# Rotary rotation of Q and K in the projection's own PSUM bank, with the cosines multiplied in place

**Profile.** How to read it: one execution, slowest core, us unless ns; L and a number is a source line. 1 busy time by engine, 2 the same in 40 slices (tenths; PEclk the granted TensorE clock), 3 DMA queues, 4 the chain that set the end, 5 groups by cost and what they waited for, 6 DMA issues and landing times.

```text
span 2617.6 us, 33276 instructions; the slowest of 8 cores (2603.5 to 2617.6 us)
## 1 busy us (share of the span) xinstructions
PE 2537.1 (97%) x12182; PEld 1166.1 (45%) x12182; DVE 1080.4 (41%) x1401; ACT 1159.4 (44%) x1319; POOL 74.9 (3%) x115
## 2 busy tenths in 40 slices
PE   5999999999989999999999999999999999999998
PEld 3444444444434444444444444444444444444443
DVE  6458887567654344444423333333331111111111
ACT  4546677755545432233336666666661111111111
POOL 1000000000000000000000000000000000000000
PEclk9999999999989999999999999999999999999999
DMA  7668777576645556455545444444543211222210
GB/s 259 210 197 243 215 246 225 197 230 235 225 160 221 225 182 236 184 208 224 202 159 177 163 172 172 175 173 159 185 161 137 109 53 73 109 109 93 109 65 33
DMA packets 79823, 452.14 MB, mean 173 GB/s; under 512 B 8880, under 2 KB 9008, under 8 KB 43952
## 3 DMA queue, kind: packets, MB, share of 16 engines
q1 hardware_dynamic: 63936, 359.82, 39.9%
q0 software_dynamic: 15728, 90.18, 9.6%
HBM read 393.35 MB, written 56.62 MB: 172 GB/s over the span
## 4 chain that ended last, share of the span: by engine, by line
PE 90%; DMA 3%; DVE 2%; ACT 2%; issue 1%; SPq 0%; ACTq 0%; DVEq 0%; POOLq 0%; POOL 0%
PE psa L697 23%; PE psb L697 22%; PE psb L703 12%; PE psa L703 12%; PE psa L521 9%; PE psa L607 4%; PE psb L607 2%; PE psa L506 2%; DMA arena<-w1s 1%; PE psb L486 1%; DVE arena L979 1%; DMA arena<-x 1%; PE psa L528 1%; ACT arena L757 1%; PE psa L529 1%
## 5 line engine op out<-in xcount | busy, mean ns | idle before, releaser
L697 PE MATMUL psa<-arena 128*128 128x512 bf16 x2880 | 632.5, 380 | 0.0
L697 PE MATMUL psb<-arena 128*128 128x512 bf16 x2752 | 601.5, 379 | 0.0
L697 PEld LDWEIGHTS psa<-arena 128*128 128x128 bf16 x2880 | 282.8, 98 | 342.0 <-issue 4.8
L697 PEld LDWEIGHTS psb<-arena 128*128 128x128 bf16 x2752 | 269.2, 98 | 324.3
L1133 DVE TENSOR_TENSOR arena<-arena 128x2048 bf16<-128x2048 bf16 (+1 forms) x129 | 204.9, 1588 | 424.7 <-ACT arena L877 424.5
L979 DVE BATCH_NORM_STATS2 arena<-arena 128x6 f32<-128x512 f32 x256 | 164.6, 681 | 503.0 <-ACT arena L936 473.4
L874 ACT ACTIVATE arena<-arena 128x2048 bf16<-128x2048 f32 (+1 forms) x132 | 263.3, 1995 | 107.0 <-PE psb L697 49.6
L521 PE MATMUL psa<-arena 128*128 128x512 bf16 x1280 | 308.2, 379 | 0.0
L703 PE MATMUL psa<-arena 128*128 128x512 fp8e4 x1408 | 305.2, 379 | 0.0
L703 PE MATMUL psb<-arena 128*128 128x512 fp8e4 x1408 | 305.2, 379 | 0.0
L906 ACT ACTIVATE arena<-psa 128x512 f32<-128x512 f32 x156 | 92.8, 597 | 470.5 <-DVE arena L1141 264.7
(11 more groups left out here) (104 smaller groups left out, 1615.2 us busy)
## 6 DMA issues: line engine op xcount, KB each, us to landing
arena<-w3s SPq DMA_DIRECT2D x88, 1024.0 KB, 5.0
arena<-w2s SPq DMA_DIRECT2D x60, 1024.0 KB, 7.0
arena<-w1s SPq DMA_DIRECT2D x88, 512.0 KB, 5.2
arena<-w1s SPq DMA_DIRECT2D x44, 1024.0 KB, 5.2
arena<-x POOLq DMA_DIRECT2D x32, 1024.0 KB, 7.1
arena<-w2s SPq DMA_DIRECT2D x56, 512.0 KB, 5.4
hids<-arena POOLq DMA_DIRECT2D x44, 512.0 KB, 6.9
arena<-wqk SPq DMA_DIRECT2D x40, 512.0 KB, 4.8
```

What stands on the lines that cost most here:

```text
L697: mm = pe.matmul(bank(unit_bank(s, tb)), qst[p % 3][:, 128 * d:128 * d + 128], q_all[:, d, 512 * tb:512 * tb + 512], start=(d == 0), stop= ...
```

**Starting point.**

| what | value |
|---|---|
| time, median of 3 runs | 2622.2 us (2619.76 to 2622.54) |
| the profiled execution's own time | 2619.19 us |
| its span on the slowest core | 2617.6 us |
| TensorE busy | 2537.1 us (97%) |
| VectorE busy | 1080.4 us (41%) |
| ScalarE busy | 1159.4 us (44%) |
| TensorE's share of the chain that ended last | 90% |

**Computes.**

```python
x = x + _layernorm(attn(_layernorm(x), Wq, Wk, Wv, Wo))
x = x + _layernorm(ffn(_layernorm(x), w1, w2, w3))
# attn: 16 query heads, 4 key heads, head size 128
q = q * cos + _rotate_half(q) * sin
k = k * cos + _rotate_half(k) * sin
qf = jax.nn.elu(q) + 1.0
kf = jax.nn.elu(k) + 1.0
# causal linear attention
state = state + k_s[..., :, None] * v_s[..., None, :]
z = z + k_s
num = jnp.einsum('bhe,bhed->bhd', q_s, state)
den = jnp.einsum('bhe,bhe->bh', q_s, z)[..., None] + EPS
...
# ffn: each weight is quantized to -1, 0, 1 against gamma
gamma = jnp.mean(jnp.abs(w))
jnp.clip(jnp.round(w / (gamma + EPS)), -1.0, 1.0)
hidden = jax.nn.sigmoid(x1) * x2
```

**Modification.** The projection of unit r accumulates in one of three rotating banks without closing the group. ScalarE copies the bank to bf16 as before, VectorE then multiplies the bank in place by the cosines, and one permutation matmul of the sine product is accumulated on top of it; the exponential and elu read that bank. V uses the same banks in the other order. In units where strips of Wq are cast, no sum of w1 or w2 is taken any more; units 0 to 12 take two sums each in place of one, and the output projection's tiles take their sums in another pattern. The loads of the second to fourth x tile are let go after earlier casts, the first tile is normalized before the statistics of the second, and the last rotation stands behind the first matmuls of the output projection. The strips of w3 for the third sum are asked for two strips earlier. The move of the first threshold leaves VectorE's order as it was.

```diff
@@ -95,9 +95,6 @@
             if strip is not None:
                 put(("u", r), "A", "wq", 2 * strip)
                 put(("u", r), "A", "wq", 2 * strip + 1)
-                gamma(("u", r), "D")
-            elif r < 16:
-                gamma(("u", r), "AD"[r % 2] )
             elif r >= 68:
                 put(("u", r), "A", "wo", 2 * (r - 68))
                 put(("u", r), "A", "wo", 2 * (r - 68) + 1)
@@ -107,7 +104,7 @@
             put(("t", n), "A", "wo", 24 + 2 * n)
             put(("t", n), "A", "wo", 25 + 2 * n)
         for i in range(NT):
-            gamma(("b", i), "ADA" if i % 2 == 0 else "AD")
+            gamma(("b", i), "ADAD" if i < 2 else "ADA")
         assert next(gam, None) is None
 
     def of(self, place, eng):
@@ -154,7 +151,7 @@
     _last[unit_bank(*_u)] = _u
 NG2 = NHC - NW2A
 G2_AT = {p: [NW2A + 2 * p, NW2A + 2 * p + 1] for p in range(NG2 // 2)}
-G3_AT = {p: [k for k in range(3 * (p - 10) // 2, 3 * (p - 9) // 2) if k < NHC] for p in range(10, 40)}
+G3_AT = {p: [k for k in range(3 * (p - 8) // 2, 3 * (p - 7) // 2) if k < NHC] for p in range(8, 40)}
 P_G2, P_G3 = 9, 40
 Q3_AT = {p: [p - 42] for p in range(42, 42 + NHC)}
 
@@ -254,7 +251,7 @@
         ktok = [b16(TMP + 1024 * n, 512) for n in range(2)]
         st = [b16(TMP + 2048 + 512 * n, 256) for n in range(2)]
         qb = [b16(TMP + 3072 + 1024 * n, 512) for n in range(2)]
-        qc, qs = b16(TMP + 5120, 512), b16(TMP + 6144, 512)
+        qs = b16(TMP + 6144, 512)
         ex = b16(TMP + 7168, 512)
         sm = [b16(TMP + 8192 + 1024 * n, 512) for n in range(2)]
         rc = f32(TMP + 10240, 512)
@@ -342,6 +339,7 @@
             return sig[(4 * hc + tb) % 2]
 
         BR = [0, 1, 2, 7, 3, 4]
+        PB = [1, 2, 0]
 
         def parts(t):
             return 4 if t == NT - 1 else 1
@@ -452,7 +450,7 @@
         def _(pool):
             for i in range(NT):
                 if 1 <= i < 4:
-                    pool.wait_ge(r_act, (4, 6, 7)[i - 1])
+                    pool.wait_ge(r_act, (2, 4, 6)[i - 1])
                 after(pool, a_xn, i - 3)
                 pool.dma_start(out=xb[i % 4], in_=x0[128 * i:128 * i + 128, :]).then_inc(x_ld[i % 4], 16)
             pool.wait_ge(t_nd, 64)
@@ -503,7 +501,7 @@
                     pe.wait_ge(r_act, PC.cast[("wv", 7)])
                 after(pe, a_v, i - 1)
                 for d in range(16):
-                    mm = pe.matmul(bank(i % 2), xn_all[:, i // 4, d, 128 * (i % 4):128 * (i % 4) + 128],
+                    mm = pe.matmul(bank((i + 1) % 2), xn_all[:, i // 4, d, 128 * (i % 4):128 * (i % 4) + 128],
                                    wvb[:, 512 * d:512 * d + 512], start=(d == 0), stop=(d == 15))
                 mm.then_inc(a_pv, 1)
 
@@ -518,15 +516,14 @@
                 w = unit_strip(r)
                 tb = q_unit(r)[1]
                 for d in range(d0, d1):
-                    mm = pe.matmul(bank(r % 2), w[:, 128 * d:128 * d + 128], xn_all[:, tb, d],
-                                   start=(d == 0), stop=(d == 15))
+                    mm = pe.matmul(bank(PB[r % 3]), w[:, 128 * d:128 * d + 128], xn_all[:, tb, d],
+                                   start=(d == 0), stop=False, skip_group_check=True)
                 return mm
 
             def rot(r):
                 pe.wait_ge(a_cs, r + 1)
-                after(pe, a_fin, r)
-                pe.matmul(bank(2), ident, qc, start=True, stop=False)
-                pe.matmul(bank(2), perm, qs, start=False, stop=True).then_inc(a_rot, 1)
+                pe.matmul(bank(PB[r % 3]), perm, qs, start=False, stop=True,
+                          skip_group_check=True).then_inc(a_rot, 1)
 
             def scores(j):
                 g, i = j // 16, j % 16
@@ -581,10 +578,9 @@
                     pe.wait_ge(a_xnt, 8 * tb + 8)
                 elif tb == 0:
                     pe.wait_ge(r_act, PC.cast[("wq", 2 * (sidx - 4) + 1)])
-                if r < 2:
-                    pe.wait_ge(a_v, 15 + r)
-                else:
-                    pe.wait_ge(a_qb, r - 1)
+                if r in (0, 2):
+                    pe.wait_ge(a_v, 15 + r // 2)
+                after(pe, a_fin, r - 2)
                 j = r - LAG
                 unit_mms(r, 0, 4)
                 if j >= 1:
@@ -607,8 +603,8 @@
                 return pe.matmul(bank(BR[u % 6]), q_all[:, oc, 128 * i:128 * i + 128],
                                  wo_t[:, oc, 512 * b:512 * b + 512], start=(oc == 0), stop=(oc == 15))
 
-            rot(NU - 1)
-            oc_next = 0
+
+            oc_at = [[0, 1], [2, 3], [4, 5, 6], [7, 8, 9], [10, 11], [12, 13], [14, 15]]
             for n in range(7):
                 j = NU + n - LAG
                 num_den(j - 1)
@@ -616,20 +612,24 @@
                     scores(j)
                     state(j)
                 if n == 0:
-                    pe.wait_ge(a_qb, NU)
+                    pe.wait_ge(a_fin, NU - 2)
                     pe.wait_ge(t_ke, 16)
-                    pe.wait_ge(t_o, 49)
                 if n == 1:
+                    pe.wait_ge(a_fin, NU - 1)
+                    for oc in range(2):
+                        wo_mm(0, oc, 1, 1)
+                if n == 2:
                     pe.wait_ge(a_fin, NU)
-                    for oc in range(2):
+                    for oc in range(4):
                         wo_mm(0, oc, 2, 2)
-                for oc in range(oc_next, oc_next + (4 if n == 6 else 2)):
+                for oc in oc_at[n]:
                     pe.wait_ge(r_act, PC.cast[("wo", 2 * oc + 1)])
-                    for b in ([0, 1, 3] if n == 0 else range(4)):
+                    for b in ([0, 3], [0, 1, 3])[n] if n < 2 else range(4):
                         mm = wo_mm(0, oc, b, b)
                         if oc == 15:
                             mm.then_inc(b_u, 1)
-                oc_next += 2
+                if n == 0:
+                    rot(NU - 1)
 
 
             def t2(i, banks):
@@ -771,7 +771,7 @@
 
             def copy_v(i):
                 act.wait_ge(a_pv, i + 1)
-                act.copy(v_all[:, i], bank(i % 2)).then_inc(a_v, 1)
+                act.copy(v_all[:, i], bank((i + 1) % 2)).then_inc(a_v, 1)
 
             act.wait_ge(setup, 1)
             act.activation(col[:, 30:31], eps_ln, AF.Ln, bias=eps_ln)
@@ -792,12 +792,12 @@
             def copy_qb(r):
                 act.wait_ge(a_p, r + 1)
                 after(act, a_cs, r - 1)
-                act.copy(qb[r % 2], bank(r % 2)).then_inc(a_qb, 1)
+                act.copy(qb[r % 2], bank(PB[r % 3])).then_inc(a_qb, 1)
 
             def exp_r(r):
                 act.wait_ge(a_rot, r + 1)
                 after(act, a_fin, r)
-                act.activation(ex, bank(2), AF.Exp).then_inc(a_exp, 1)
+                act.activation(ex, bank(PB[r % 3]), AF.Exp).then_inc(a_exp, 1)
 
             def recip(j):
                 act.wait_ge(t_nd, j + 1)
@@ -993,7 +993,9 @@
                                   OP.subtract, OP.mult).then_inc(a_xn, 1)
 
             stat1(0)
-            for i in range(NT):
+            norm1(0)
+            stat1(1)
+            for i in range(1, NT):
                 if i + 1 < NT:
                     stat1(i + 1)
                 norm1(i)
@@ -1005,8 +1007,8 @@
                 if r == 0:
                     dve.wait_ge(cs_ld, 32)
                 dve.wait_ge(a_qb, r + 1)
+                dve.tensor_tensor(bank(PB[r % 3]), bank(PB[r % 3]), cos_t[:, 512 * tb:512 * tb + 512], OP.mult)
                 after(dve, a_rot, r)
-                dve.tensor_tensor(qc, qb[r % 2], cos_t[:, 512 * tb:512 * tb + 512], OP.mult)
                 dve.tensor_tensor(qs, qb[r % 2], sin_t[:, 512 * tb:512 * tb + 512], OP.mult).then_inc(a_cs, 1)
 
             def clip(r):
@@ -1017,7 +1019,7 @@
                 sidx, tb = q_unit(r)
                 dst = (kf_all[:, sidx] if sidx < 4 else q_all[:, sidx - 4])[:, 512 * tb:512 * tb + 512]
                 dve.wait_ge(a_min, r + 1)
-                dve.scalar_tensor_tensor(dst, bank(2), 1.0, ex, OP.add, OP.max).then_inc(a_fin, 1)
+                dve.scalar_tensor_tensor(dst, bank(PB[r % 3]), 1.0, ex, OP.add, OP.max).then_inc(a_fin, 1)
 
             def masked(j):
                 dve.wait_ge(t_s, j + 1)
@@ -1103,6 +1105,8 @@
                 stat_o(0, b)
             use_pieces(("b", 0))
             for i in range(1, NT + 1):
+                if i == 14:
+                    threshold(0, 5, 1)
                 stat_o(i - 1, 3)
                 aggr_o(i - 1)
                 neg_mean(i - 1)
@@ -1119,8 +1123,6 @@
                     dve.wait_ge(r_act, PC.cnt[last]["A"])
                     dve.wait_ge(r_dve, PC.cnt[last]["D"])
                     dve.reduce_sum(gsum[:, 0:1], gcol[:, 0:88], axis=AXL.X).then_inc(g_sum, 1)
-                if i == 13:
-                    threshold(0, 5, 1)
                 if i >= 14:
                     s = i - 14
                     dve.wait_ge(c_sgn, SC.signs[("q", s)])
```

**Forecast.** The prediction took TensorE to set the pace in the 80 projection units. Its terms, 17 + 8 + 2 = 27 us saved, gave 2595 us; it forecast 2596 us, range 2583 to 2609.

**Effect.** The kernel now needs 1.5% less time.

The changed kernel takes 2582.7 us (median) against 2621.7 us; the ratio is 0.9848, with a 95% interval of 0.9829 to 0.9867.

The account below looks back on a forecast made before the run.

Parts of the forecast that it names:

- 17 for 80 matmuls: Projection units: each loses the identity matmul, one of two rotation matmuls, 80 x 0.214 = 17 us saved.
- 8 for waits that fall away: Projection units: three rotating banks and strips without sums take away perhaps 8 us of TensorE's waits.
- That TensorE paces the units: The 80 projection units: TensorE sets the pace, issuing matmuls without a gap, 214 ns each.
- That VectorE would have room: Projection units: VectorE's idle 42.0 and 22.3 us absorb 17 us taken from TensorE and 21 us of added PSUM product.
- the remaining reorderings I take as neutral: All reorderings not priced elsewhere in the forecast: no effect on the time, nothing in the sum.
- Start and tail: Order of work at start and tail: 2 us saved for both together.
- The strongest way to slower: Units: in-place product far above 689 ns, VectorE paces, 0.4 us more each, about 2629 us; chance of slower 0.04.

**Why the prediction was wrong.**

**The main cause, and the part that was right.** The change saves 39 us (ratio 0.9848, 0.9829 to 0.9867), and 23.8 of the 34.7 us that the trace places, by stages on the mean of the cores, lie in the 80 projection units: 388.8 us before, 365.0 after. They have two causes: one matmul less in each unit, which was worth 13.8 us where both rotations ran on one chip with the same weight sums, and the weight sums moved out of the units that load strips of Wq, worth 12.2 us where both places ran on one chip with the new rotation. The forecast had 25 us there, 17 for 80 matmuls and 8 for waits that fall away. That TensorE paces the units was right: with one matmul added back to each unit, in another place, they took 380.8 us, and 367.6 without it on the same chip. That VectorE would have room was right too: the in-place product took 697 ns where 689 were taken, and TensorE's rotation waited for VectorE for 1.6 us in all.

**The split of that part was off, and its sum right in part by luck.** The matmuls brought less than their 17 us. On one chip and with the weight sums in their new places, the units took 381.4 us with the old rotation and 367.6 with the new one, 13.8 us; the matmul added back cost 13.2. In the last 50 units an added matmul cost its full 0.216 us, in the first 29 only 3.0 us for all 29, because the transfers pace there at times: units 0 to 12 now load two sums each, and TensorE was busy for 17.90 of 20 us in such a stretch, with the DMA engines busy for 96%. The waits brought the rest, some 10 us in place of 8, and by the sums: with everything but their new places the units took 379.8 us, 12.2 more than with them on the same chip. TensorE's wait for VectorE at the rotation, between 108 and 495 us and on the mean of the cores, was 7.5 us before, 7.1 with the new rotation and the old places of the sums, 2.5 with the old rotation and the new places, and 0.6 with both. The three rotating banks, to which the forecast gave a part of these 8 us, did not remove it.

**Whether the two gains add is not shown.** Against the kernel before, the rotation alone gave 9.0 us in the units and the sums alone 7.4, together 23.8. The missing 7.4 us can be an effect of the two on each other: where a strip of Wq and a sum are loaded in the same unit the transfers pace (254 to 280 GB/s, DMA engines busy for 93 to 96% of the time, TensorE for 15.66 to 17.93 of 20 us), and a unit with one matmul less would only wait longer. But they can also be the chip, on which the kernel before ran up to 16 us longer by the mean of the cores and was not traced.

**The step that failed: "the remaining reorderings I take as neutral".** The gap between the output projection and the first feed-forward matmul fell from 13.5 to 6.9 us, and this term was missing from the sum: the other places of the weight sums in the output projection were put at nothing, without a reason. The ring's last sums set when the first strip of w1 may be loaded for its signs. The chain that ended last, in the kernel before, at this place (start, duration, what):

```profile
747.38 1.16 ACT arena L739 x2
...
748.68 4.79 DMA arena<-w1s
...
753.61 2.00 ACT arena L874
```

ScalarE takes a sum of the ring until 748.54 us, only then is the strip loaded, and the signs wait for it, while the work of the normalization on which TensorE's last transposes ahead of the feed-forward part depend stands behind them (those transposes waited for 10.7 us before the change and for 4.9 after it). In the changed kernel the sums end two tiles sooner (tile 12 instead of 14), so the strip is there, and ScalarE goes on from a copy to the signs (its timeline: start, duration, line, idle time before it):

```profile
713.80 0.58 ACT L828 COPY arena<-psb 128x512 f32<-128x512 f32 x1 [2.87 <-PE psb L603]
714.28 2.00 ACT L874 ACTIVATE arena<-arena 128x2048 bf16<-128x2048 f32 x1
```

With nothing changed but the sums spread to end in tile 14 again, the gap was 14.0 us and ScalarE waited for 6.6 us for the strip. The kernel before with the new places of the sums had a gap of 7.0 us. So the early end of the sums is shown to be the cause, in both directions.

**A term that was too small.** Start and tail were given 2 us together and brought 5.2: 1.4 before the first unit and 3.8 between the end of the units and the end of the output projection. With the last rotation put back right behind the last unit, 1.8 of the 3.8 us were lost again in the one run of it: TensorE stood idle for 2.0 us there, and after it matmuls came every 0.43 us for a while, where others come every 0.216. The forecast gave the 2 us without working them out. Of the 11.6 us that TensorE waited at the old rotation, the longest wait, 2.8 us, is this last rotation behind the units; 8.8 us lie in the units. The 1.4 us at the start are no more than the scatter: the first unit began between 105.4 and 110.4 us on the cores of the changed kernel.

**What is left.** The stages on the mean of the cores give 34.7 us, the slowest cores 37.2, the medians of the runs 39.0. The last 4 us are the spread of the cores and of the executions, and no cause was found for them. Without them the forecast was 8 us short of the sum of the stages, 27 to 34.7; with them the time fell just under its range.

**The strongest way to slower** needed the in-place product to pace the units. VectorE does come close to it, as the busy times of the changed kernel show in units that hold a sum:

```profile
core 0: us, PE busy (x) PEld busy (x) DVE busy (x) ACT busy (x) POOL busy (x), PEclk, DMA share, GB/s
...
267.00:287.00 20.00, 20.00 (x104) 9.38 (x102) 19.25 (x35) 14.64 (x26) 0.00 (x0) 1.00 0.77 223
...
307.00:327.00 20.00, 20.00 (x104) 9.40 (x102) 14.81 (x30) 16.75 (x25) 0.00 (x0) 1.00 0.68 213
```

It is busy for 19.25 of 20 us there and 14.81 in the units with strips, which let it catch up; TensorE is busy throughout, and the matmul added to each of these units cost its full 0.216 us, so TensorE paces them. The Trainium skill, page "VectorE: DVE Perf Modes", section "The perf-mode tier table (the rule you actually need)", gives a product of two tensors the doubled rate on bf16 in SBUF and the plain rate with any operand in PSUM; this trace agrees in the direction, with 423 ns for the old product and 697 ns, 1.65 times as long, for the new one of the same 512 columns.

**What to carry to other kernels.**

Before a reordering of side work is called neutral, ask what its last piece releases: here the end of some weight sums set the load of the next stage's first strip, and 6.6 us hung on it, which the chain of waits at the stage's end already showed. A matmul taken out counts in full only in units that TensorE paces: 0.216 us each in the last units here, some 0.10 in the first 29, where transfers pace at times. So such a gain is priced unit by unit, with the loads that each unit has after the change. An elementwise product in place in PSUM can spare TensorE a matmul; its price is VectorE's rate on PSUM, which is hidden only as long as VectorE has idle time left in the stage.

**What the runs showed of the hardware.**

A wait of TensorE cost more than its length: shortly behind idle times of 2.0 and 2.8 us at the last rotation, matmuls of 512 columns followed one another by 0.43 us instead of 0.216, the spacings of the two clock levels of 1.2 and 2.4 GHz. The granted clock was 0.57 there between 484 and 488 us of the one run and 0.59 between 505 and 509 us of the other, that is mostly the lower level. In the kernel before it was 0.83 to 0.87 on the eight cores between 740 and 780 us, around the gap ahead of the feed-forward part. The Trainium skill, page "TensorE: Matmul & The Clock Gate", section "Wait — 56ns, not 53.3ns?", has 426.7 and 215.7 ns for these spacings, and the traces agree.

With all 8 cores loading, a core's transfers reached 248 to 290 GB/s in those stretches of 20 or 40 us shown here in which its DMA engines were busy for 93 to 97% of the time; in most of these TensorE stood idle in part, at most for 4.3 of 20 us.
